# Second attention in two bursts of score units a pair, with the copy of V moved to ScalarE and its bias to GpSimd

## The chip, the cores and the metric

One Trainium2 chip, one of its cores. The metric is the device time of one launch in microseconds (us), the median of several runs. The engines named are TensorE (PE; its weight loads are PEld), VectorE (DVE), ScalarE (ACT), GpSimd (POOL) and SyncE (SP), which here only starts DMAs. Each runs its own list of instructions in order and waits on semaphores for the others.

## The reference

Four layers follow each other on x (4 batches, 512 tokens, 128 channels), each with a layer norm ahead and a residual sum behind: an attention of 16 heads of 8 channels, a channel mixing block, an attention of 16 heads of 64 channels, and the mixing block again. The change is in the second attention:

```python
QKV = inputs @ Wqkv_w.T + Wqkv_b              # 3 x 16 heads x 64
scores = jnp.einsum('bhqd,bhkd->bhqk', Q, K) / math.sqrt(HEAD_DIM)
scores = scores + mask[None, None]            # causal: no key behind its query
m = jnp.max(scores, axis=-1, keepdims=True)
z = jnp.exp(scores - m)
S = z / (jnp.sum(z, axis=-1, keepdims=True) + ghost.reshape(1, -1, 1, 1))
A = jnp.einsum('bhqk,bhkd->bhqd', S, V)
return A.transpose(0, 2, 1, 3).reshape(b, s, NHEAD * HEAD_DIM) @ Wo_w.T + Wo_b
```

With 512 tokens and tiles of 128 there are four query tiles; by the mask query tile i needs the keys of tiles 0 to i, that is (i+1) x 128 columns of scores.

## The kernel before

The program is five hand-written instruction lists, one for each engine, held together by semaphores. The second attention is a loop over 32 pairs of heads, 8 pairs for each of 4 batches (`step_b(n)` on each engine; p = n mod 8 is the place of a pair in its batch, written p0 to p7 here). The order in `step_b` is the order on that engine; there is no planner and no priority.

What a pair n does. **Score units.** `scores(n, i)` is one query tile for both heads: six matmuls (three passes of split fp32, two heads on the two halves of the rows), into PSUM banks 0 and 1 for even i, 2 and 3 for odd i. So unit i can start only when the exponentials of unit i-2 have read its banks (`wait(pe, c.s_exp, ...)`). **Maxima.** `maxima_b(n, i)` on VectorE masks the scores, writes them back and gives the row maxima. **Exponentials.** `exponentials_b(n, i)` on ScalarE. **Squares.** `turn_squares(n, i)` on VectorE transposes the exponentials in 32 x 32 squares; when the pair's four are done, 16 DMAs (12 issued by SyncE, 4 by ScalarE, `exchange`) swap the squares, so that keys lie on the partitions. **Values.** `all_values(n - 3)`: probabilities times V, three pairs behind the scores. **Division and output.** ScalarE copies the sums out (`keep_output_b`), GpSimd makes the reciprocals and widens them (`widen_reciprocals`), TensorE turns them, ScalarE copies them (`keep_reciprocals`), GpSimd multiplies (`divide_output`), TensorE applies the output weights one pair later (`output_product_b`).

Beside this each pair prepares the next. `project_next(n)` on TensorE makes q and k of pair n+1 in banks 7 and 5; ScalarE rounds them to the high half (`high`, semaphores `qb_hi`, `kb_hi`), VectorE takes the low half (`low`, semaphores `qb_lo`, `kb_lo`), and with that the banks are free. In p0, p1, p2 and p4 (`VALUE_STEPS`) TensorE then projects two blocks of V into banks 5 and 7, after waiting for those semaphores:

```python
if v % 2 == 0:
    pe.wait_ge(c.kb_lo, n + 2)
else:
    pe.wait_ge(c.qb_lo, n + 2)
```

and VectorE copies each out with the bias (`keep_values_b`, L1319, semaphore `vb_ok`). `project_next` of the next pair waits for these copies, since it writes the same banks. In p3, p5, p6 and p7 parts of the mixing block of an earlier batch stand in that place and begin with the same wait for `kb_lo` (L1065); its elementwise parts run on VectorE (statistics in p3 and p5, L435 and L438 in p4, L470 and L477 in p7, L1332 in p6).

The order within one pair before the change. TensorE: unit 0, next projections, unit 1, values, unit 2, V projection or mixing, unit 3, output product, reciprocals. VectorE: maxima 0, squares 3 of the pair before, maxima 1, low halves, squares 0, maxima 2, squares 1, copies of V, maxima 3, squares 2. ScalarE: high halves, exponentials 0 and 1, exchange, copy of the sums, exponentials 2, exchange, copy of the reciprocals, exponentials 3.

## Time and profile before

| | |
|---|---|
| median of 3 runs | 589.66 us (586.99, 589.66, 589.82) |
| the profiled execution | 586.81 us, of which 585.0 us are the span from first to last instruction |
| PE busy | 541.1 us, 92% |
| DVE busy | 506.4 us, 87% |
| ACT busy | 393.8 us, 67% |
| POOL busy | 293.6 us, 50% |

The profile's first part gives these shares over the whole span. The second attention runs from 243.11 us, where its first score matmul starts, to the last pair's, which starts at 544.61 us; the first attention lies before, the last two batches of mixing behind. In a timeline, matmuls are pipelined and their ends overlap the start of the next; what an instruction costs TensorE is therefore best read from start to start.

### The profile page before, as it was taken

Reading aid. Unit: us, or ns where it says so; the run is one execution under the profiler, and the core shown is the slowest. Engines: PE = TensorE matmul, PEld = TensorE weight load, DVE = VectorE, ACT = ScalarE, POOL = GpSimd, SP = SyncE. Lnnn points to the kernel's source line nnn. Section 1 sums busy time; section 2 is a strip of 40 time slices with the busy share of each in tenths; the row PEclk is TensorE's granted clock in tenths of the full one; section 3 lists DMA queues with packets and bytes.
Section 4 is the critical chain, followed back from the end, with each engine's and each line's share of the span. In section 5 each row is a group of like instructions: output and inputs, shape, how many; then the busy total and the mean of one; then the engine's idle time right before and its main releaser. Section 6 shows DMA issues by size and latency. Waiting matters only on the chain. (4 is left out here: it accounts for less than half of the span.)

```text
span 585.0 us, 11471 instructions
## 1 busy us (share of the span) xinstructions
PE 541.1 (92%) x3551; PEld 309.3 (53%) x3551; DVE 506.4 (87%) x1227; ACT 393.8 (67%) x993; POOL 293.6 (50%) x315
## 2 busy tenths in 40 slices
PE   6999999999999999778999999999999999999895
PEld 5534334433443444455566566566665656665573
DVE  4988898898889774599999999999999899999764
ACT  3058788788878776566687667686775776767622
POOL 6145769436424565210775436673548652536510
PEclk9989999999999799898999999999999999999999
DMA  5753211411511000036767676667675767585711
GB/s 148 241 179 109 90 56 53 130 37 37 180 37 38 1 1 1 2 105 166 198 165 180 168 193 175 163 163 188 169 191 136 202 153 206 155 222 139 210 32 36
DMA packets 39933, 73.92 MB, mean 126 GB/s; under 512 B 10048, under 2 KB 16576, under 8 KB 39744
## 3 DMA queue, kind: packets, MB, share of 16 engines
q1 hardware_dynamic: 33344, 59.91, 38.9%
q10 hardware_dynamic: 6528, 13.28, 7.1%
q8 instruction: 28, 0.46, 0.3%
q14 instruction: 33, 0.27, 0.2%
HBM read 12.47 MB, written 7.86 MB: 35 GB/s over the span
## 5 line engine op out<-in xcount | busy, mean ns | idle before, releaser
L1169 DVE TENSOR_REDUCE neg_max<-ps 128x1 f32<-128x512 f32 x256 | 161.4, 684 | 21.8 <-PE ps L762 20.3
L1495 ACT ACTIVATE probs<-ps 128x512 f32<-128x512 f32 x256 | 139.0, 609 | 39.4 <-PE ps L769 39.0
L1564 ACT ACTIVATE probs<-ps,neg_max_b 128x128 f32<-128x128 f32 (+3 forms) x256 | 133.0, 531 | 28.0 <-DVE neg_max_b L1262 27.1
L1262 DVE CUSTOM_DVE_ANT_0 ps<-ps,causal_mask 128x128 f32<-128x128 f32 (+3 forms) x256 | 118.0, 502 | 5.4 <-PE ps L906 5.2
L1272 DVE STREAM_TRANSPOSE probs<-probs 128x256 f32<-128x256 f32 (+1 forms) x124 | 104.0, 839 | 6.4 <-ACT probs L1564 6.4
L906 PE MATMUL ps<-stack 64*128 64x128 f32 (+3 forms) x768 | 93.4, 349 | 6.8 <-ACT probs L1564 6.6
L762 PE MATMUL ps<-stack,q_stack 32*128 32x512 f32 x256 | 79.2, 502 | 9.6 <-DVE neg_max L1169 8.2
L769 PE MATMUL ps<-q_stack,stack 32*128 32x512 f32 x256 | 81.5, 501 | 1.3 <-DVE xn_lo L1205 1.3
L906 PEld LDWEIGHTS ps<-stack 64*128 64x128 f32 x768 | 57.4, 185 | 42.3 <-ACT probs L1564 26.4
L762 PEld LDWEIGHTS ps<-stack,q_stack 32*128 32x128 f32 x256 | 31.1, 183 | 82.6 <-DVE neg_max L1169 56.9
L792 PE MATMUL ps<-probs,v_a 128*32 128x512 f32 x512 | 70.5, 623 | 4.0 <-ACT probs L1495 2.9
L1854 POOL TENSOR_TENSOR o_sb<-o_sb,pre 128x512 f32<-128x512 f32 x15 | 19.4, 1291 | 90.4 <-ACT pre L1572 90.4
L1564 ACT ACTIVATION_READ_ACCUMULATOR probs<-ps,neg_max_b 128x1 f32 x256 | 53.1, 208 | 0.0
L1793 POOL TENSOR_TENSOR inv_a<-o_tok,minus_one 128x16 f32<-128x16 f32 x15 | 43.7, 2910 | 13.2 <-ACT o_tok L1478 10.0
L947 PE MATMUL ps<-probs,v_b 128*64 128x512 f32 (+3 forms) x336 | 49.9, 439 | 0.0
L1839 POOL TENSOR_TENSOR inv_b<-den_b,minus_one 128x8 f32<-128x8 f32 x29 | 47.8, 1648 | 2.3
L1249 DVE SCALAR_TENSOR_TENSOR stack<-ps,bqkb,stack 128x512 fp32r<-128x512 f32 x64 | 45.0, 744 | 4.0 <-ACT stack L1551 4.0
L1551 ACT ACTIVATE stack<-ps,bqkb 128x512 fp32r<-128x512 f32 x64 | 41.0, 697 | 4.5 <-PE ps L348 4.5
L1854 POOL TENSOR_TENSOR a_chan<-a_chan,pre 128x512 f32<-128x512 f32 x14 | 19.5, 1392 | 44.6 <-ACT pre L1572 44.6
L1572 ACT ACTIVATE pre<-ps 128x512 f32<-128x512 f32 x29 | 17.3, 597 | 36.2 <-PE ps L927 36.2
L319 POOL TENSOR_SCALAR xn<-x_res,mean_var,rstd 128x128 f32<-128x128 f32 x52 | 40.7, 794 | 1.6 <-PE ps L339 0.6
L769 PEld LDWEIGHTS ps<-q_stack,stack 32*128 32x128 f32 x256 | 32.3, 184 | 7.8 <-ACT probs L1495 2.8
(179 smaller groups left out, 901.5 us busy)
## 6 DMA issues: line engine op xcount, KB each, us to landing
probs<-probs SPq DMA_DIRECT2D x252, 104.0 KB, 2.6
q_stack<-probs SPq DMA_DIRECT2D x120, 104.0 KB, 2.6
probs<-probs ACTq DMA_DIRECT2D x84, 104.0 KB, 2.7
q_stack<-probs ACTq DMA_DIRECT2D x40, 104.0 KB, 2.8
stack<-rows_k SPq DMA_DIRECT2D x15, 256.0 KB, 2.7
q_stack<-rows_q SPq DMA_DIRECT2D x15, 256.0 KB, 3.0
rows_k<-stack SPq DMA_DIRECT2D x13, 256.0 KB, 3.0
rows_q<-stack SPq DMA_DIRECT2D x12, 256.0 KB, 3.2
```

Of the source, the lines that this page charges most:

```text
L762: pe.matmul(n_slot("N", s, i, a), q_stack(s)[r, qt * P:(qt + 1) * P], k_stack(s)[r, :], start=True, stop=True).then_inc(c.n_ps, 1)
L769: pe.matmul(t_slot("T", n, a), k_stack(g)[r, kt * P:(kt + 1) * P], q_turned(g)[r, :], start=True, stop=True).then_inc(c.t_ps, 1)
L792: mm = pe.matmul(ps[BLK * j:BLK * (j + 1), 7, :], c.v_a[:, b % 2, kt, GROUP * (g % GROUPS) + j, :], probs(j, kt), start=(kt == 0), stop=(k ...
L906: mm = pe.matmul(ps[:, 2 * (i % 2) + a, 0:w], part(n, q_part)[rows, q], part(n, k_part)[rows, 0:w], start=(q_part, k_part) == (0, 2), stop ...
L947: mm = pe.matmul(out, c.v_b[:, kt, h * HD_B:(h + 1) * HD_B], turned(n)[:, :, first:first + P - kt * SQ], start=(kt == 0), stop=(kt == TILE ...
L1169: dve.tensor_reduce(c.neg_max[:, s % 2, j + a, qt:qt + 1], ps[:, n_bank(("N", s, i, a)), :], AX_X, ALU.max, negate=True).then_inc(c.n_free, 1)
L1249: dve.scalar_tensor_tensor(out=part(n, 2 * which + 1), in0=ps[:, bank, :], scalar=c.bqkb[:, which, n % PAIRS:n % PAIRS + 1], in1=part(n, 2 ...
L1262: dve.tensor_tensor_reduce(out=s, in0=s, in1=c.causal_mask[:, S - w:S], scale=-1.0, scalar=FLOAT_MAX, op0=ALU.add, op1=ALU.min, accum_out= ...
L1272: dve.transpose(to, p_rows(i).rearrange("p a (k g q) -> p a k g q", g=QUADS, q=SQ))\
L1495: act.activation(probs(j + a, kt), ps[:, t_bank(("T", n, a)), :], ACT.Exp, scale=SCALE_A)\
L1564: act.activation(p_rows(i)[:, a, :], ps[:, 2 * (i % 2) + a, 0:w], ACT.Exp, scale=-1.0, bias=c.neg_max_b[:, h, i:i + 1], accum_out=c.sum_b[ ...
L1839: pool.tensor_tensor(c.inv_b[:, n % 4, :, :], c.den_b[:], c.minus_one[:].rearrange("p (a b) -> p a b", a=1).broadcast_to([P, 2, TILES]), A ...
```

## The change

The four score units of a pair take the query tiles in the order 3, 0, 2, 1 (`TILE_OF`) instead of 0, 1, 2, 3. On TensorE units 0 and 1 stand together at the head of the pair, and units 2 and 3 together behind the values; the next projections and the values lie between the two. VectorE and ScalarE follow in that order: maxima 0 and 1, then the squares of units 2 and 3 of the pair before, then the low halves, then maxima 2 and 3 and squares 0 and 1. The high halves on ScalarE move behind the exponentials of units 0 and 1. The copy of V leaves VectorE: ScalarE copies it without bias (semaphore `vb_sb`), which frees the bank, and GpSimd adds the bias in SBUF one pair later (`vb_ok`).

```diff
+    TILE_OF = (3, 0, 2, 1)
...
             def scores(n, i):
-                w = (i + 1) * P
-                q = slice(i * P, (i + 1) * P)
+                w = (tile_of(i) + 1) * P
+                q = slice(w - P, w)
...
             def project_next(n):
-                wait(pe, c.vb_ok, values_before(n))
+                wait(pe, c.vb_sb, values_before(n))
...
                 scores(n, 0)
+                scores(n, 1)
                 if n == 0:
                     pe.wait_ge(c.oa_sb, STEPS)
+                    turn_batch(B - 1)
                 if n + 1 < ALL:
                     project_next(n)
-
-                scores(n, 1)
-                if n == 0:
-                    turn_batch(B - 1)
                 if n >= 3:
                     all_values(n - 3)
                 scores(n, 2)
+                scores(n, 3)
                 if p in VALUE_STEPS:
...
-                scores(n, 3)
                 if n >= 4:
                     output_product_b(n - 4)
...
@@ VectorE, step_b
                 maxima_b(n, 0)
+                maxima_b(n, 1)
                 if n >= 1:
+                    turn_squares(n - 1, 2)
                     turn_squares(n - 1, 3)
-                maxima_b(n, 1)
                 if n + 1 < ALL:
                     low(n + 1, 0, c.qb_hi, c.qb_lo)
                     low(n + 1, 1, c.kb_hi, c.kb_lo, 5)
...
+                maxima_b(n, 2)
+                maxima_b(n, 3)
                 if n < ALL - 1:
                     turn_squares(n, 0)
                     turn_squares(n, 1)
-                if p in VALUE_STEPS:
-                    for v in (0, 1):
-                        keep_values_b(values_before(n) + v)
...
@@ ScalarE
+            def keep_values_b(v):
...
+                act.activation(c.v_b[:, kt, half * S:(half + 1) * S], ps[:, value_bank(v), :], ACT.Copy)\
+                   .then_inc(c.vb_sb, 1)
...
-                if n + 1 < ALL:
-                    high(n + 1, 0, c.qb_ps, c.qb_hi)
-                    high(n + 1, 1, c.kb_ps, c.kb_hi, 5)
                 exponentials_b(n, 0)
                 exponentials_b(n, 1)
+                if n + 1 < ALL:
+                    high(n + 1, 0, c.qb_ps, c.qb_hi)
+                    high(n + 1, 1, c.kb_ps, c.kb_hi, 5)
...
                 exponentials_b(n, 2)
                 if n >= 1:
                     exchange(act, n - 1, 3, (2, 3))
+                exponentials_b(n, 3)
...
+                if p in VALUE_STEPS:
+                    for v in (0, 1):
+                        keep_values_b(values_before(n) + v)
                 if n >= 3:
                     keep_reciprocals(n - 3)
-                exponentials_b(n, 3)
@@ GpSimd
+            def bias_values(n):
...
+                    pool.wait_ge(c.vb_sb, v + 1)
+                    pool.tensor_tensor(c.v_b[:, kt, heads], c.v_b[:, kt, heads], c.bvb[:, heads], ALU.add)\
+                        .then_inc(c.vb_ok, 1)
...
                 if n >= 3:
                     widen_reciprocals(n - 3)
+                if (n - 1) % PAIRS in VALUE_STEPS:
+                    bias_values(n - 1)
```

The tail after the last pair follows the new order of the tiles (which transposes of the last pair wait for which exponentials); the instructions there stay the same.

TensorE in a pair p3 of the second attention, before, from the first values to the next pair's first projection. L906 is a score unit, L947 the values, L339 a layer norm's transposes, L973 the output product, L927 the reciprocals, L346 the next projection:

```order
L947 MATMUL ps<-probs,v_b 64x512 x2
L947 MATMUL ps<-probs,v_b 64x4x96 x2
L947 MATMUL ps<-probs,v_b 64x4x64 x2
L947 MATMUL ps<-probs,v_b 64x4x32 x2
L906 MATMUL ps<-stack 128x384 x6
L339 MATMUL ps<-ident,xn 128x128 x4
L906 MATMUL ps<-stack 128x512 x6
L973 MATMUL ps<-wob,a_chan 128x128 x4
L927 MATMUL ps<-ident,a_tok 128x128 x4
L906 MATMUL ps<-stack 128x128 x6
L346 MATMUL ps<-xn_hi,wb_hi 128x512
```

The same stretch of the same pair in the changed program, where the line numbers are 5 higher (L911 is a score unit, L952 the values):

```order
L952 MATMUL ps<-probs,v_b 64x512 x2
L952 MATMUL ps<-probs,v_b 64x4x96 x2
L952 MATMUL ps<-probs,v_b 64x4x64 x2
L952 MATMUL ps<-probs,v_b 64x4x32 x2
L911 MATMUL ps<-stack 128x384 x6
L911 MATMUL ps<-stack 128x256 x6
L339 MATMUL ps<-ident,xn 128x128 x4
L978 MATMUL ps<-wob,a_chan 128x128 x4
L932 MATMUL ps<-ident,a_tok 128x128 x4
L911 MATMUL ps<-stack 128x512 x6
L911 MATMUL ps<-stack 128x128 x6
L346 MATMUL ps<-xn_hi,wb_hi 128x512
```

The units of 384 and 256 columns now stand next to each other, and so do those of 512 and 128 at the head of the next pair.

VectorE in a pair of the second attention, before, from its first maxima to the low halves (L1262 maxima, L1272 squares, L1249 low halves of q and k):

```order
L1262 ISA ps,neg_max_b<-ps,causal_mask 128x128 [waits s_exp,s_ps]
L1262 ISA neg_max_b 128x1
L1262 ISA ps,neg_max_b<-ps,causal_mask 128x128
L1262 ISA neg_max_b 128x1
L1272 STREAM_TRANSPOSE probs<-probs 128x2x4x4x32 [waits s_exp]
L1262 ISA ps,neg_max_b<-ps,causal_mask 128x256 [waits s_ps]
L1262 ISA neg_max_b 128x1
L1262 ISA ps,neg_max_b<-ps,causal_mask 128x256
L1262 ISA neg_max_b 128x1
L1249 SCALAR_TENSOR_TENSOR stack<-ps,bqkb,stack 128x512 [waits qb_hi]
L1249 SCALAR_TENSOR_TENSOR stack<-ps,bqkb,stack 128x512 [waits kb_hi]
```

The same in the changed program (L1266 maxima, L1277 squares, L1253 low halves):

```order
L1266 ISA ps,neg_max_b<-ps,causal_mask 128x512 [waits s_exp,s_ps]
L1266 ISA neg_max_b 128x1
L1266 ISA ps,neg_max_b<-ps,causal_mask 128x512
L1266 ISA neg_max_b 128x1
L1266 ISA ps,neg_max_b<-ps,causal_mask 128x128 [waits s_ps]
L1266 ISA neg_max_b 128x1
L1266 ISA ps,neg_max_b<-ps,causal_mask 128x128
L1266 ISA neg_max_b 128x1
L1277 STREAM_TRANSPOSE probs<-probs 128x2x3x4x32 [waits s_exp]
L1277 STREAM_TRANSPOSE probs<-probs 128x2x2x4x32 [waits s_exp]
L1253 SCALAR_TENSOR_TENSOR stack<-ps,bqkb,stack 128x512 [waits qb_hi]
L1253 SCALAR_TENSOR_TENSOR stack<-ps,bqkb,stack 128x512 [waits kb_hi]
```

Ahead of the low halves stand now the longest maxima of the pair (512 columns) and two squares of 768 and 512 columns instead of one of 1024.

## Rows read from the trace of the kernel before

**Rows 1.** Windows: third batch; its pairs p1, p2; p3 to the next p0. Columns: first line.

```profile
core 0: us, PE busy (x) PEld busy (x) DVE busy (x) ACT busy (x) POOL busy (x), PEclk, DMA share, GB/s
397.38:476.12 78.74, 76.71 (x517) 49.53 (x516) 75.28 (x209) 55.80 (x165) 45.24 (x46) 1.00 0.68 175
407.78:427.16 19.38, 19.38 (x129) 12.60 (x128) 18.33 (x49) 13.21 (x40) 8.27 (x8) 1.00 0.69 180
427.16:486.51 59.35, 57.33 (x390) 36.92 (x389) 56.93 (x161) 42.60 (x125) 36.96 (x38) 1.00 0.67 173
```

**Rows 2.** Timeline of TensorE: start us, us, engine line op, tiles, count; one pair.

```profile
427.16 0.55 PE L906 MATMUL ps<-stack 64*128 64x128 f32 x6
427.64 0.50 PE L346 MATMUL ps<-xn_hi,wb_hi 128*128 128x512 f32 x1
...
429.26 0.62 PE L906 MATMUL ps<-stack 64*128 64x256 f32 x6
429.81 2.37 PE L947 MATMUL ps<-probs,v_b 128*64 128x512 f32 x16
432.11 0.79 PE L906 MATMUL ps<-stack 64*128 64x384 f32 x6
...
433.42 0.96 PE L906 MATMUL ps<-stack 64*128 64x512 f32 x6
```

**Rows 3.** Timeline of TensorE: the one place with two score units back to back.

```profile
259.11 1.25 PE L906 MATMUL ps<-stack 64*128 64x512 f32 x12
```

**Rows 4.** Waits in the third batch: engine line, waited for: us in total, times, longest.

```profile
PEld ps L906 <- ACT probs L1564: 5.3, 16, 0.7
...
PEld ps L346 <- DVE stack L1249: 1.9, 4, 1.0
...
PE ps L388 <- DVE stack L1249: 1.0, 1, 1.0
```

**Rows 5.** Groups of VectorE in the third batch: count, busy us, mean ns, idle before.

```profile
L1272 DVE STREAM_TRANSPOSE probs<-probs 128x768 f32<-128x768 f32 (+3 forms) x32 | 26.8, 838 | 1.5 <-ACT probs L1564 1.5
...
L1249 DVE SCALAR_TENSOR_TENSOR stack<-ps,bqkb,stack 128x512 fp32r<-128x512 f32 x16 | 11.2, 743 | 0.0
...
L1319 DVE TENSOR_TENSOR v_b<-ps,bvb 128x512 f32<-128x512 f32 x8 | 5.0, 663 | 0.0
...
L438 DVE SCALAR_TENSOR_TENSOR v_a<-v_a,mu,xt 128x512 f32<-128x512 f32 x1 | 1.8, 1777 | 0.0
...
L285 DVE BATCH_NORM_STATS2 stats<-x_res 128x6 f32<-128x128 f32 x8 | 1.7, 270 | 0.0
```

**Rows 6.** Timeline of VectorE: maxima of 512 columns, squares of 768, maxima of 128.

```profile
434.57 0.67 DVE L1262 CUSTOM_DVE_ANT_0 ps<-ps,causal_mask 128x512 f32<-128x512 f32 x1
...
435.80 0.97 DVE L1272 STREAM_TRANSPOSE probs<-probs 128x768 f32<-128x768 f32 x1
...
437.94 0.27 DVE L1262 CUSTOM_DVE_ANT_0 ps<-ps,causal_mask 128x128 f32<-128x128 f32 x1
```

**Rows 7.** Timeline of ScalarE: a DMA issue, exponentials of 512 and 128, high halves.

```profile
434.18 0.53 ACTq L631 DMA_DIRECT2D probs<-probs  x1
...
436.44 0.68 ACT L1564 ACTIVATE probs<-ps,neg_max_b 128x512 f32<-128x512 f32 x1
...
437.76 1.27 ACT L1551 ACTIVATE stack<-ps,bqkb 128x512 fp32r<-128x512 f32 x2
...
439.24 0.40 ACT L1564 ACTIVATE probs<-ps,neg_max_b 128x128 f32<-128x128 f32 x1
```

**Rows 8.** Page, part 5: a ScalarE copy out of PSUM, a GpSimd tensor_tensor.

```profile
L1572 ACT ACTIVATE pre<-ps 128x512 f32<-128x512 f32 x29 | 17.3, 597 | 36.2 <-PE ps L927 36.2
...
L1854 POOL TENSOR_TENSOR o_sb<-o_sb,pre 128x512 f32<-128x512 f32 x15 | 19.4, 1291 | 90.4 <-ACT pre L1572 90.4
```

**Rows 9.** Timeline of SyncE's queue: the exchanges of two pairs.

```profile
430.58 17.49 SPq L631 DMA_DIRECT2D probs<-probs  x24
```

**Rows 10.** Timeline of TensorE: the last pair's second score unit.

```profile
546.70 0.62 PE L906 MATMUL ps<-stack 64*128 64x256 f32 x6 [1.54 <-ACT probs L1564]
```

More of the change, by code:

```diff
@@ L1130, in _ @@
             for a in range(2):
-                for i in range(3):
+                for i in TILE_OF[:3]:
                     turn_last(i, 0, a)
+            for a in range(2):
                 turn_last(2, 2, a)
+                mm = turn_last(3, 2, a)
+            mm.then_inc(c.end_turned, 1)
             pe.wait_ge(c.s_exp, UNITS_OF_PAIR * ALL)
-            turn_last(3, 0, 0).then_inc(c.end_turned, 1)
-            turn_last(3, 0, 1).then_inc(c.end_turned, 1)
-            turn_last(3, 2, 0)
-            turn_last(3, 2, 1).then_inc(c.end_turned, 1)
+            turn_last(TILE_OF[3], 0, 0).then_inc(c.end_turned, 1)
+            turn_last(TILE_OF[3], 0, 1).then_inc(c.end_turned, 1)
             for a in range(2):
@@ L1270, in turn_squares @@
                     wait(dve, blocks_in(n), BLOCKS_IN * (n // 2))
-                to = squares(n).rearrange("p g (a s q) -> p a s g q", a=2, s=SLOTS)[:, :, bass.ds(i, i + 1, step=3), :, :]
-                dve.transpose(to, p_rows(i).rearrange("p a (k g q) -> p a k g q", g=QUADS, q=SQ))\
+                t = tile_of(i)
+                to = squares(n).rearrange("p g (a s q) -> p a s g q", a=2, s=SLOTS)[:, :, bass.ds(t, t + 1, step=3), :, :]
+                dve.transpose(to, p_rows(t).rearrange("p a (k g q) -> p a k g q", g=QUADS, q=SQ))\
                    .then_inc(c.squares_ok, 2)
@@ L1311, in keep_last @@
                 dve.tensor_copy(last_turned(which), ps[:, bank, :]).then_inc(c.end_dve, 1)
-            def keep_values_b(v):
-                kt, half = value_tile(v)
-                b = v // (2 * TILES)
-                dve.wait_ge(c.vb_ps, v + 1)
-                wait(dve, c.ob_ps, PAIRS * b if half else PAIRS * b - PAIRS // 2)
-                dve.tensor_tensor(c.v_b[:, kt, half * S:(half + 1) * S], ps[:, value_bank(v), :],
-                                  c.bvb[:, half * S:(half + 1) * S], ALU.add).then_inc(c.vb_ok, 1)
             def add_output_b(b):
@@ L1427, in _ @@
             divide_last(END)
-            keep_last(1, 0, 0)
-            keep_last(3, 5, 4)
+            keep_last(1, 5, 4)
+            keep_last(2, 0, 0)
             keep_last(5, 3, 3)
@@ L1554, in exponentials_b @@
             def exponentials_b(n, i):
-                w = (i + 1) * P
+                t = tile_of(i)
+                w = (t + 1) * P
                 if n == 0 and i == 0:
@@ L1563, in exponentials_b @@
                     act.wait_ge(c.s_max, UNITS_OF_PAIR * n + 2 * i + a + 1)
-                    act.activation(p_rows(i)[:, a, :], ps[:, 2 * (i % 2) + a, 0:w], ACT.Exp,
-                                   scale=-1.0, bias=c.neg_max_b[:, h, i:i + 1], accum_out=c.sum_b[:, h, i:i + 1])\
+                    act.activation(p_rows(t)[:, a, :], ps[:, 2 * (i % 2) + a, 0:w], ACT.Exp,
+                                   scale=-1.0, bias=c.neg_max_b[:, h, t:t + 1], accum_out=c.sum_b[:, h, t:t + 1])\
                        .then_inc(c.s_exp, 1)
@@ L1584, in keep_output_b @@
                    .then_inc(c.ob_sb, 1)
+            def keep_values_b(v):
+                kt, half = value_tile(v)
+                b = v // (2 * TILES)
+                act.wait_ge(c.vb_ps, v + 1)
+                wait(act, c.ob_ps, PAIRS * b if half else PAIRS * b - PAIRS // 2)
+                act.activation(c.v_b[:, kt, half * S:(half + 1) * S], ps[:, value_bank(v), :], ACT.Copy)\
+                   .then_inc(c.vb_sb, 1)
             def input_high_b(b, bank=7):
@@ L1674, in _ @@
             keep_reciprocals(END)
-            keep_last(2, 1, 1)
+            keep_last(3, 1, 1)
             keep_last(4, 2, 2)
@@ L1848, in widen_reciprocals @@
                                    .broadcast_to([P, TILES, 2, HD_B]), ALU.add).then_inc(c.wide_ok, 1)
+            def bias_values(n):
+                for v in (values_before(n), values_before(n) + 1):
+                    kt, half = value_tile(v)
+                    heads = slice(half * S, (half + 1) * S)
+                    pool.wait_ge(c.vb_sb, v + 1)
+                    pool.tensor_tensor(c.v_b[:, kt, heads], c.v_b[:, kt, heads], c.bvb[:, heads], ALU.add)\
+                        .then_inc(c.vb_ok, 1)
             def divide_output(n):
```

16 lines of the change are left out of this document (7 added, 9 removed).

## The prediction, made before the changed kernel was run

> **What bounds the kernel now.** I read first the windows of one batch [rows 1]: eight pairs take 78.74 us, TensorE is busy for 76.71 of them and VectorE for 75.28, at the full clock (1.00, the upper of its two levels, 2.4 GHz). ScalarE (55.80) and GpSimd (45.24) have room. So two engines are nearly full at once, and what relieves only one of them is soon stopped by the other. The split by place says where: in p1 and p2 TensorE has no idle time at all in 19.38 us while VectorE has 1.05; in the six pairs from p3 to the next p0 TensorE idles for 2.0 of 59.35 us and VectorE is busy for 56.93.
>
> The timeline of TensorE comes second [rows 2]: from start to start a unit of 128 columns costs 427.64 - 427.16 = 0.48 us, the next projections 1.62, the values 2.30. The waits third [rows 4]: TensorE's own waits are small, and the larger ones are for VectorE's low halves (L1249), one of 1.0 at the mixing product L388 in p5, others ahead of a projection (L346). VectorE's groups come last [rows 5].
>
> **TensorE: what the bursts save.** Each unit stands alone now and is entered from, and left to, matmuls that use the whole rows of the array. Once in the trace two units follow each other, and there 12 matmuls of 512 and 128 columns take 1.25 us [rows 3]; apart they take 0.96 and 0.55 [rows 2], together 1.51. Joining two units saves 0.26 us. A pair has two bursts: 0.52 us a pair, 4.16 a batch, 16.6 for 32 pairs. The unit work itself is the same, only its order changes. For the second burst (384 and 256 columns) no row exists; its units show the same start and end costs, so I take 0.26 as well; nothing saved there would halve the sum to 8.3.
> By the Trainium skill, TensorEngine Tiling (Array Packing), Key Properties, a change of the tiling mode drains TensorE, but a change of tile within a mode does not. By this rule the joined units of the row dropped two changes for 0.26 us, 0.13 each, while a pair goes from eight changes to five, since projections and values (128x128 and 128x64) still differ: 0.39 a pair and 12.5 us in all, where the rows give 16.6.
>
> **VectorE: what leaves and what moves.** The copies of V (L1319) go: 8 a batch, 5.0 us [rows 5], 1.25 in each of p0, p1, p2 and p4. That leaves 75.28 - 5.0 = 70.3 us a batch. The maxima and squares are the same instructions in another order.
> The order costs something. Ahead of the low half of k stood maxima of 128 columns, one square of 1024 and maxima of 256, about 2.3 us; now maxima of 512 (two of 0.59 and 0.64, from 434.57 to 435.80), of 128 (0.44, from 437.94) and squares of 768 and 512 (0.89 and 0.63) stand there, 3.2 us [rows 6]. The high halves that it needs now come behind four exponentials.
>
> I lay out one pair from its first score matmul at 0. TensorE: first burst 1.2, projections 1.6, values 2.3, second burst 0.79 + 0.62 - 0.26 - 0.07 = 1.1 [rows 2, 3] (0.07 is what a unit's busy time runs past the next start, 0.55 against 0.48); it stands at the V projection (or mixing) at 6.2 and waits there for the low half of k. VectorE starts at 1.0, when the 512 columns are there; its first maximum is out at 1.7, ScalarE starts at about 1.85, needs 1.32 for two exponentials of 512 (436.44 to 437.76), 0.7 for two of 128, and 1.27 for the high halves [rows 7], done at 4.5 and 5.1. VectorE is free at 4.2, waits 0.36 for the first, and needs 1.40 for both low halves: 6.0. So the margin at TensorE's wait is 0.2 us. Before it was 1.4: VectorE started at 0.6, had the low half at 4.3, and TensorE came for it at 5.7 (432.11 + 0.72 - 427.16 [rows 2]). From now on every delay of VectorE at a pair's start goes straight to TensorE.
>
> VectorE's pair is then 7.75 us of work plus the 0.36: 8.1. TensorE's floor is 9.2 in p0, p1, p2 (19.38/2 - 0.52 [rows 1]): no trouble there. From p3 on VectorE has extras: statistics in p3 and p5 (0.8 for four L285 and 0.4 behind them), L438, 1.8, with its partner and the residual in p4 [rows 5]. Over the six pairs from p3 to the next p0 its sum is 56.93 less two pairs' copies (2.5) plus six waits of 0.36 (2.2), that is 56.6 us. TensorE's is 59.35 - 6 x 0.52 = 56.2 with its present waits, 54.2 without. VectorE decides: 57 with a little for the wait at the start of the stretch. The batch becomes 57 + 18.3 = 75.3 us.
>
> **ScalarE and GpSimd.** The two copies cost ScalarE 2 x 0.6 [rows 8] in four pairs of eight; it has 23 us idle in a batch [rows 1], so the work is hidden, but not its place. In the layout the maxima of unit 2 begin at 6.0 and its exponentials end at 7.8; two DMA issues of 0.53 or more [rows 7] stand between these and unit 3's, which end at 9.5; the copies end at 10.6. TensorE asks for the bank at 9.2 + 1.2 = 10.4. That is 0.2 to 0.3 late in p1, p2 and p3 (in p5 VectorE's delay covers it): 0.7 a batch, and the batch is 76.0.
> The bias adds, two instructions as L1854 at 1.3 us [rows 8], come on GpSimd behind the widened reciprocals, 2.6 us in four pairs where it idles for more than that, and the values that need them come at least a pair later: nothing.
> What they do to VectorE is bounded from both sides. L438, whose inputs are all in SBUF, takes 1.78 us where the same operation with one input in PSUM (L1249) takes 0.74 [rows 5]; that is 1.04 for one meeting with GpSimd, or 16.6 us if one met every pair of bias adds (16). The other end is nothing: the 16 low halves of a batch average 0.743 us although GpSimd works for 45 of the 78.7 us [rows 1, 5].
> The Trainium skill, SBUF — State Buffer, section SBUF: two separate sides, states that VectorE with two SBUF inputs and a GpSimd instruction exclude each other for a whole instruction. By this rule the bias adds could block only such operations, and p1, p2, p3 and p5, where they run, have none beside them; by the row's end it is 16.6. I take nothing.
>
> **DMA.** SyncE's twelve issues a pair take 17.49/2 = 8.7 us [rows 9] with one wait in between; their start, behind the last squares, moves from about 3.4 to 4.3 us into the next pair. The values come two pairs later. A stretch of pairs under 8 us would be stopped here, and none is.
>
> **Ends.** The opening pair turns a batch of the first attention earlier, behind VectorE's division: 0.6 lost. The last pair has a wait of 1.54 [rows 10] for exponentials that the new order covers with the values: 1.5 gained.
>
> **The sum.** 78.74 - 76.0 = 2.7 us a batch, 4 x 2.7 = 10.8; the first three pairs have no values and lose waits, and the last batch has fewer extras on VectorE, together 1.3; the ends 0.9: 13.0 us. From the profiled execution, 586.81, that is 573.8 us; the median of the runs lies 2.85 higher, 589.66, and the same difference gives 576.7. I forecast 576.5.
>
> **Rivals.**
> 1. TensorE alone decides. VectorE has 70.3 us of work in a batch; if its delay in p3 to p0 is taken up by the idle time of p1 and p2, the batch is 78.74 - 4.16 = 74.6, or 72.6 with the waits gone as well. For it: VectorE's total has room. Against it: the margin of 0.2 at each wait. Four batches and the ends give 17.5 to 25.5 us: 564 to 572.
> 2. The bursts do not come together: the second unit of a burst waits for exponentials of unit 3 of the pair before, which end at 9.5 where TensorE comes at 10. If that is missed by half a microsecond in most pairs, the 0.52 are gone, and only VectorE's relief in the six pairs remains: 583 to 589, within 0.5% or little faster. TensorE shows 16 waits for exponentials a batch already, 5.3 us on the weight loads [rows 4].
> 3. ScalarE becomes the bound by its place in the loop. `project_next` waits for copies that are last in ScalarE's row; behind it hang the high halves, the low halves and the next scores. It decides from 0.8 us beyond my layout, since 16 pairs x 0.8 are the whole gain. A second pair of DMA issues on that path (1.2 us) would make it 16 x 1.2 = 19 us lost, 596 us. For it: four more issues and four units in a row on an engine that runs in order. Against: it idles for 30% of a batch.
>
> **Chances.** The forecast's case, 572 to 583, 0.54; rival 1, 0.22; rival 2, 0.14; rival 3, 0.10. A measurement of this kernel can tell about 0.5%, 3 us. Faster takes the first two and a third of rival 2: 0.81; same, the rest of it and a little of rival 3: 0.11; slower 0.08. Range: 566 to 587, which leaves out the best end of rival 1 and most of rival 3.
>
> **What would show it.** Twelve score matmuls in a row in about 1.2 us, twice a pair. Pairs p1 and p2 at 9.2 to 9.5 us. In p4, p5, p6 and p0 waits of TensorE for the low halves that are longer than now, 0.3 to 1.6 us, and VectorE without idle time from p3 to p0. Waits of `project_next` for ScalarE's copies under 0.4 us. The transposes at their old times. The forecast is wrong if TensorE's waits for VectorE vanish (rival 1), or if the largest new wait is for ScalarE (rivals 2 and 3).

## The result and the profile after

The changed kernel takes 583.36 us (median of 12 runs, 578.63 to 588.45) against 589.57 before: 0.989 of it, with a 95% interval from 0.985 to 0.993. Run once more it gave 581.24 against 588.92, 0.989 (0.984 to 0.995). So 6 to 8 us were gained where 13 were forecast: the direction is right, the size about half. A few executions of a kernel run over 1.5% longer than its fastest one, at a lower granted clock; they are left out of every ratio here, and the profiles of `only_copy` and `best3` below are of such executions, so that stretches at the full clock are read from them and not whole times.

The first attention, whose code is the same, ends between 239 and 250 us in the profiles of all kernels here, so a whole time compares badly with another from one execution. I therefore cut the second attention by the first score matmul of pairs 0, 8, 16, 24 and 31 (the traces' starts of L906 before, L911 after), and count the end from there to the span's end. Two executions of each kernel, in us:

| stretch | before | before, again | changed | changed, again | change of the means | forecast |
|---|---|---|---|---|---|---|
| pairs 0 to 7 | 75.53 | 76.41 | 76.69 | 77.23 | +1.0 | about -2.7 |
| pairs 8 to 15 | 78.74 | 78.72 | 76.50 | 76.52 | -2.2 | -2.7 |
| pairs 16 to 23 | 78.74 | 78.73 | 76.11 | 76.12 | -2.6 | -2.7 |
| pairs 24 to 30 | 68.49 | 68.48 | 68.04 | 66.92 | -1.0 | about -3.4 |
| pair 31 to the end | 40.41 | 40.47 | 39.56 | 39.96 | -0.7 | -1.5 |
| sum | 341.9 | 342.8 | 336.9 | 336.8 | -5.6 | -13.0 |

(The forecast's 1.3 for the first three pairs and the last batch is put half to each here, and its 0.6 lost at the opening to the first line: -2.7 - 0.65 + 0.6.) The repeating batches came as forecast, to half a microsecond each. What is missing lies in the first batch and the last, and in the end.

The windows of the changed kernel: the third batch, its p1 and p2, and p3 to the next p0, in the columns of [rows 1]:

```profile
399.48:475.59 76.11, 72.97 (x517) 50.52 (x516) 69.82 (x201) 59.42 (x174) 54.90 (x54) 1.00 0.71 180
409.37:428.04 18.67, 18.31 (x129) 13.05 (x129) 16.24 (x45) 15.26 (x46) 13.21 (x12) 1.00 0.74 188
428.04:485.48 57.44, 54.70 (x389) 37.49 (x389) 53.59 (x157) 43.63 (x127) 41.66 (x42) 1.00 0.71 178
```

TensorE's busy time fell by 3.7 us a batch, VectorE's by 5.5, but the batch by 2.6: both engines idle now where they did not, 3.1 and 6.3 us. The timeline of TensorE in p2 answers to [rows 2, 3]: two bursts of twelve, with the waits of one pair.

```profile
418.79 1.25 PE L911 MATMUL ps<-stack 64*128 64x512 f32 x12
420.15 0.50 PE L346 MATMUL ps<-xn_hi,wb_hi 128*128 128x512 f32 x1
...
421.74 2.38 PE L952 MATMUL ps<-probs,v_b 128*64 128x512 f32 x16
424.05 1.15 PE L911 MATMUL ps<-stack 64*128 64x384 f32 x12
425.12 0.50 PE L346 MATMUL ps<-wb_hi,xn_hi 128*128 128x512 f32 x1
```

TensorE's waits in the same batch (engine line, waited for: us in total, times, longest; small ones are left out by the view), to be laid beside [rows 4]:

```profile
PE ps L346 <- DVE stack L1253: 1.0, 2, 0.5
PE ps L346 <- DVE xn_lo L1328: 0.7, 1, 0.7
PE ps L911 <- ACT probs L1554: 0.5, 1, 0.5
PE ps L339 <- DVE stack L1253: 0.4, 1, 0.4
PE ps L346 <- ACT v_b L1582: 0.4, 2, 0.3
```

Three kinds stand side by side: VectorE's low halves, ScalarE's exponentials of unit 3 inside the first burst, and ScalarE's copies of V behind it. I added up how far the distances between the starts of matmuls exceed what they are without a wait (about 0.23 inside the first burst, 0.20 behind it and before the V projection or mixing) over pairs 8 to 23 of the same profile. A batch has 0.94 us inside the first burst, 1.49 behind it (0.75 of it the copies of V in p1 to p3, the rest L1328 in p7), and 1.87 for low halves behind the second burst. This sum is used below.

VectorE's groups in that batch (count, busy us, mean ns, idle before), beside [rows 5]:

```profile
L1253 DVE SCALAR_TENSOR_TENSOR stack<-ps,bqkb,stack 128x512 fp32r<-128x512 f32 x16 | 11.3, 747 | 2.4 <-ACT stack L1540 2.4
...
L438 DVE SCALAR_TENSOR_TENSOR v_a<-v_a,mu,xt 128x512 f32<-128x512 f32 x1 | 0.8, 754 | 0.0
```

### The profile page after: what moved, and what is told of

The parts are those of the page before. It is cut to its first block and busy times, and to the rows that moved or that the text cites. A ratio compares the mean times of both kernels' runs of the same rounds, so it can differ in the third digit from the quotient of the medians.

```text
span 583.2 us, 11503 instructions
## 1 busy us (share of the span) xinstructions
PE 533.6 (91%) x3551; PEld 315.0 (54%) x3551; DVE 484.3 (83%) x1195; ACT 407.3 (70%) x1025; POOL 332.6 (57%) x347
## 5 line engine op out<-in xcount | busy, mean ns | idle before, releaser
L1554 ACT ACTIVATE probs<-ps,neg_max_b 128x512 f32<-128x512 f32 (+3 forms) x256 | 132.1, 527 | 51.1 <-DVE neg_max_b L1266 47.7
L1266 DVE CUSTOM_DVE_ANT_0 ps<-ps,causal_mask 128x512 f32<-128x512 f32 (+3 forms) x256 | 117.7, 522 | 14.9 <-PE ps L911 14.3
L1277 DVE STREAM_TRANSPOSE probs<-probs 128x1024 f32<-128x1024 f32 (+1 forms) x124 | 97.1, 821 | 0.0
L911 PE MATMUL ps<-stack 64*128 64x512 f32 (+3 forms) x768 | 81.2, 337 | 6.0 <-ACT probs L1554 6.0
L797 PE MATMUL ps<-probs,v_a 128*32 128x512 f32 x512 | 72.4, 638 | 4.0 <-ACT probs L1484 2.9
L911 PEld LDWEIGHTS ps<-stack 64*128 64x128 f32 x768 | 60.5, 185 | 28.0 <-ACT probs L1554 12.8
L1253 DVE SCALAR_TENSOR_TENSOR stack<-ps,bqkb,stack 128x512 fp32r<-128x512 f32 x64 | 45.3, 747 | 17.2 <-ACT stack L1540 17.2
L1859 POOL TENSOR_TENSOR v_b<-v_b,bvb 128x512 f32<-128x512 f32 x32 | 40.2, 1279 | 25.5 <-ACT v_b L1582 25.5
L952 PE MATMUL ps<-probs,v_b 128*64 128x512 f32 (+3 forms) x336 | 50.1, 440 | 0.5 <-issue 0.5
L1866 POOL TENSOR_TENSOR o_sb<-o_sb,pre 128x512 f32<-128x512 f32 x15 | 20.3, 1356 | 45.3 <-ACT pre L1562 45.3
L319 POOL TENSOR_SCALAR xn<-x_res,mean_var,rstd 128x128 f32<-128x128 f32 x52 | 43.1, 841 | 2.0 <-PE ps L339 1.0
L952 PEld LDWEIGHTS ps<-probs,v_b 128*64 128x64 f32 x336 | 22.5, 137 | 30.5 <-issue 27.1
L1759 POOL CAST max_cols<-neg_max 128x16 fp32r<-128x16 f32 x16 | 3.8, 239 | 61.4 <-DVE neg_max L1173 61.4
```

The source lines that it names most:

```text
L797: mm = pe.matmul(ps[BLK * j:BLK * (j + 1), 7, :], c.v_a[:, b % 2, kt, GROUP * (g % GROUPS) + j, :], probs(j, kt), start=(kt == 0), stop=(k ...
L911: mm = pe.matmul(ps[:, 2 * (i % 2) + a, 0:w], part(n, q_part)[rows, q], part(n, k_part)[rows, 0:w], start=(q_part, k_part) == (0, 2), stop ...
L952: mm = pe.matmul(out, c.v_b[:, kt, h * HD_B:(h + 1) * HD_B], turned(n)[:, :, first:first + P - kt * SQ], start=(kt == 0), stop=(kt == TILE ...
L1253: dve.scalar_tensor_tensor(out=part(n, 2 * which + 1), in0=ps[:, bank, :], scalar=c.bqkb[:, which, n % PAIRS:n % PAIRS + 1], in1=part(n, 2 ...
L1266: dve.tensor_tensor_reduce(out=s, in0=s, in1=c.causal_mask[:, S - w:S], scale=-1.0, scalar=FLOAT_MAX, op0=ALU.add, op1=ALU.min, accum_out= ...
L1277: dve.transpose(to, p_rows(t).rearrange("p a (k g q) -> p a k g q", g=QUADS, q=SQ))\
```

## The experiments

My theory after the first comparison: in the repeating batches the accounting held, and the shortfall is made of waits at the two ends of the second attention, where other waits bind. The rivals I set against it: the bursts save less than counted; the copies of V on ScalarE cost more; or VectorE's wait for ScalarE's high halves is the price. Each run was compared with the kernel before on the same chip.

**The two halves of the change, each alone.** `only_copy` is the kernel before with ScalarE's copies and GpSimd's bias; `only_order` has the bursts, with VectorE's copies behind the squares of units 0 and 1.

ScalarE's row in `only_copy` against the kernel before, and the two rows of `only_order` against the changed kernel that show the difference (ScalarE loses the copies, VectorE has them):

```diff
+                if p in VALUE_STEPS:
+                    for v in (0, 1):
+                        keep_values_b(values_before(n) + v)
                 if n >= 3:
                     keep_reciprocals(n - 3)
                 exponentials_b(n, 3)
```

```diff
-                    wait(pe, c.vb_sb, values_before(n))
+                    wait(pe, c.vb_ok, values_before(n))
...
-                if p in VALUE_STEPS:
-                    for v in (0, 1):
-                        keep_values_b(values_before(n) + v)
                 if n >= 3:
                     keep_reciprocals(n - 3)
```

> The change's second half alone: ScalarE copies V ahead of the exponentials of unit 3 and GpSimd adds the bias, while the score units stand in the old order, two of them apart. The steady batch of before is 78.7 us (first score product of pair 16 to that of pair 24), of the changed kernel 76.5. My account (VectorE is what decides in p3 to p0, and eight copies of V leave it, 5.0 us a batch): about half of the change's steady gain comes without the bursts, a batch of 77.2 to 78.2, 584 to 587 us in all, because TensorE still pays for the units that stand apart. Rival 'the bursts are the whole gain': 78.7 a batch or a little more, since ScalarE's copies delay its exponentials, 589 to 592 us. Rival 'the copies are the whole gain': 76.5 a batch, 583 us.

> The change's first half alone: the score units stand in two bursts a pair with query tiles 3 and 0, then 2 and 1, while VectorE still copies V and adds its bias, behind the squares of units 0 and 1; neither ScalarE nor GpSimd touches V. My account: the bursts save TensorE 0.5 us a pair, but VectorE keeps its 5.0 us of copies a batch and decides four to five pairs of eight, so little of it shows: a batch of 77.7 to 79.5, 586 to 592 us. Rival 'the bursts are the whole gain': 76.5 a batch, 583 us. Rival 'a burst needs the copies gone': VectorE's copies now stand where TensorE's values wait for them, above 80 a batch, over 595 us.

Measured: 585.61 us, 0.990 (0.985 to 0.995), batches of 77.74 and 77.79; and 591.10 us, 1.002 (0.998 to 1.005), batches of 78.33 and 78.38. One half gains 1.0 us a batch, the other 0.4, both together 2.2 to 2.6. In `only_copy` the whole gain is one pair: p5 falls from 10.24 to 9.15, since the mixing no longer waits 1.0 for VectorE [rows 4]. In p1 and p2 nothing is gained, as its window shows: TensorE has no idle time in 19.39 us, as before [rows 1].

```profile
414.21:433.60 19.39, 19.39 (x129) 12.59 (x128) 16.11 (x45) 15.39 (x44) 13.25 (x12) 1.00 0.69 179
```

In `only_order` the waits of TensorE in the third batch show where the bursts went: the mixing in p5 waits 1.4 us for the low half, more than before.

```profile
PE ps L388 <- DVE stack L1253: 1.4, 1, 1.4
PE ps L346 <- DVE stack L1253: 1.0, 2, 0.5
```

So in a batch neither half is the gain by itself: each relieves one of two engines, and the other stops it. That was the forecast's main point. The times of a launch don't show it as well: `only_copy` (0.990) can't be told from the changed kernel (0.989).

**Only TensorE put back.** `units_apart` is the changed kernel with units 1 and 3 moved back behind the projections.

```diff
                 scores(n, 0)
-                scores(n, 1)
...
                 if n + 1 < ALL:
                     project_next(n)
+                scores(n, 1)
...
                 scores(n, 2)
-                scores(n, 3)
...
+                scores(n, 3)
                 if n >= 4:
                     output_product_b(n - 4)
```

> The changed kernel with TensorE alone put back: score unit 1 stands behind the next pair's projections again and unit 3 behind the projection of V or the mixing, so that no two units of scores stand side by side; the order of tiles, and the work of VectorE, ScalarE and GpSimd, are those of the changed kernel. My account: 0.26 us for each of two bursts a pair is lost again where TensorE decides, and later second units hold up VectorE's maxima elsewhere: a batch of 77.5 to 79.5 instead of 76.5, 587 to 593 us. Rival 'the bursts saved nothing, what was gained came from VectorE alone': 76.5 a batch, 583 us.

Measured: 617.03 us, 1.047 (1.042 to 1.053), batches of 84.6 and 84.2. The expectation missed by 5 us a batch. The timeline of VectorE in p1 of the third batch shows why; it now starves in the middle of a pair, waiting for scores:

```profile
427.62 0.30 DVE L1267 CUSTOM_DVE_ANT_0 ps<-ps,causal_mask 128x128 f32<-128x128 f32 x1 [1.00 <-PE ps L911]
...
433.27 0.43 DVE L1267 CUSTOM_DVE_ANT_0 ps<-ps,causal_mask 128x256 f32<-128x256 f32 x1 [1.27 <-PE ps L911]
```

It idles 2.39 of 10.47 us there. My reading is that VectorE, ScalarE and the projections' low halves form a ring with TensorE, and that a late second unit goes once around it; no run tests the ring by itself. The run says that the order of all engines belongs together; it does not price the joining of units. That price is read from pairs in which TensorE has no idle time in either order: p1, p2 and p3 take 9.69, 9.70 and 8.68 in `only_copy` and 9.07, 9.10 and 8.06 in `dma_late` below (pairs 9 to 11), 0.60 to 0.62 a pair for two bursts.

**ScalarE's DMA issues.** In the changed kernel two exchange DMAs stand on ScalarE between the exponentials of unit 2 and those of unit 3. Its timeline at pair 24, and TensorE's at the start of pair 25:

```profile
484.19 1.61 ACTq L636 DMA_DIRECT2D q_stack<-probs  x1
485.90 0.47 ACT L1554 ACTIVATE probs<-ps,neg_max_b 128x256 f32<-128x256 f32 x1 [1.54 <-DVE probs L1277]
...
486.81 1.08 ACT L1582 ACTIVATE v_b<-ps 128x512 f32<-128x512 f32 x2
```

```profile
485.48 0.96 PE L911 MATMUL ps<-stack 64*128 64x512 f32 x6
486.97 0.55 PE L911 MATMUL ps<-stack 64*128 64x128 f32 x6 [0.53 <-ACT probs L1554]
487.94 0.51 PE L346 MATMUL ps<-xn_hi,wb_hi 128*128 128x512 f32 x1 [0.42 <-ACT v_b L1582]
```

One issue took 1.61 us; most take 0.5 to 0.9. ScalarE's exponential began when the issue ended, the burst was broken by 0.53, and the projections waited another 0.42 for the copies of V. `dma_late` moves both issues behind the exponentials of unit 3, the copies of V and the copy of the reciprocals; `dma_mid` moves them only behind the exponentials.

```diff
                 exponentials_b(n, 2)
-                if n >= 1:
-                    exchange(act, n - 1, 3, (2, 3))
                 exponentials_b(n, 3)
...
                 if n >= 3:
                     keep_reciprocals(n - 3)
+                if n >= 1:
+                    exchange(act, n - 1, 3, (2, 3))
```

> The changed kernel with ScalarE's two exchange DMAs of a pair issued behind the exponentials of unit 3, the copies of V and the copy of the reciprocals, instead of ahead of them. My account of part of the shortfall: a DMA issue on ScalarE takes 0.5 us and once took 1.6 in the last batch, all of it ahead of the exponentials that TensorE's next scores and values wait for; behind them it delays nothing at once: 0.2 to 0.4 us less in p1 to p4, 1 to 2 us a batch at most, 578 to 582 us. Rival 'the exponentials of unit 3 have slack, TensorE's waits are for VectorE': no change, 583 us. Rival 'the exchange is late then': the mixing and the output's reciprocals wait for the landing (two us after the issue), 585 to 592 us.

> The changed kernel with ScalarE's two exchange DMAs of a pair issued directly behind the exponentials of unit 3, but still ahead of the copies of V and of the reciprocals (dma_late had them behind those as well). It separates two delays that dma_late removed together. My account: TensorE's wait inside the first burst (0.64 us in p4, 0.1 to 0.2 in p0 and p6, 0.4 to 0.8 in pairs 3, 25 and 27) is for exponentials 3 and goes; its wait behind the burst (0.2 to 0.33 us in p1, p2, p3) is for the copies of V, which end no earlier than before, and stays. A batch of 75.9 to 76.3, the median 578 to 581. Rival 'the DMA issue itself is what the copies wait for, and it is cheaper where no semaphore is waited on': both waits go and it equals dma_late, 0.979 of before.

Measured: `dma_late` 577.49 us, 0.979 (0.974 to 0.984); `dma_mid` 581.18 us, 0.988 (0.982 to 0.994), no better than the changed kernel as far as these times can tell. The added-up waits separate the two delays as expected: inside the first burst 0.94 goes to nothing in both; behind it 1.49 goes to 0.09 in `dma_late` and only to 1.25 in `dma_mid` (batches of 76.44 and 75.64). In the repeating batches `dma_late` is worth little, 76.50 to 75.82 and 76.11 to 76.14: TensorE then comes earlier to the low halves and waits there, 4.03 us a batch instead of 1.87. A part of that is a new delay on VectorE. Its L477 in p7 takes 1.40 us, since GpSimd's product L1866 has begun before it, and 0.69 in the changed kernel and in `dma_mid`, where L477 begins first; VectorE goes from it without a pause to the next pair's maxima. The 0.7 that p7 gains (9.32 to 8.64) is lost again in p0 (9.89 to 10.60). No run separates this from TensorE's coming earlier. TensorE's waits of `dma_late` in its third batch:

```profile
PE ps L346 <- DVE stack L1253: 2.7, 3, 1.4
PE ps L339 <- DVE stack L1253: 1.1, 2, 0.8
```

The gain is at the ends: pairs 0 to 7 take 75.13 and pairs 24 to 30 take 66.13, 1.6 to 2.1 and 0.8 to 1.9 less than in the two profiles of the changed kernel. Pair 3 falls from 9.42 to 8.68. The one profile of `dma_mid` has ends nearly as short (75.81 and 66.02), though its launch times show no gain; so the ends don't tell the two edits apart, only the waits behind the first burst do.

**VectorE's wait for the high halves.** `high_early` puts ScalarE's high halves of q and k between the exponentials of units 0 and 1; `best2` has that and the late DMAs.

```diff
                 exponentials_b(n, 0)
-                exponentials_b(n, 1)
                 if n + 1 < ALL:
                     high(n + 1, 0, c.qb_ps, c.qb_hi)
                     high(n + 1, 1, c.kb_ps, c.kb_hi, 5)
+                exponentials_b(n, 1)
```

> The changed kernel with ScalarE's high halves of q and k between the exponentials of units 0 and 1 instead of behind both. It takes away VectorE's wait for them (2.4 us a batch) at the price of exponentials 1 that end 1.3 us later. My prediction charged 0.36 us a pair for that wait: then a batch falls from 76.3 to 74.5 to 75.8, 577 to 582 us. Rival 'VectorE has the time in most pairs, and TensorE's values wait for exponentials 1 instead': a batch of 77 to 79, 585 to 592 us.

> The exchange DMAs of ScalarE behind the exponentials of unit 3 (dma_late, 577.5 us in its own comparison, 0.979 of before) together with the high halves between exponentials 0 and 1. If VectorE is what now decides in p7 and p0, where dma_late left TensorE waiting 1.4 us for the low half of q, both gains add: a batch of 74.5 to 75.5, 571 to 576 us. Rival 'one wait only takes the other's place': no better than dma_late, 577 to 580 us.

Measured: 578.39 us, 0.983 (0.978 to 0.988), batches of 75.49 and 75.18; and 573.07 us, 0.974 (0.969 to 0.978), batches of 74.83 and 74.44. In `high_early` TensorE's waits for low halves are gone (1.87 to 0.07 a batch); in `best2` the one line left in its third batch is a new one, the second burst's second unit waiting for exponentials 1:

```profile
PE ps L911 <- ACT probs L1554: 1.7, 3, 1.0
```

The two edits alone take 0.3 and 1.0 us from a batch of 76.3 (mean of two), together 1.7: that fits a TensorE that waits for two engines and, with one of them early, waits for the other.

**The opening, the half clock, and a repeat.** `after_again` is the changed kernel unaltered, `before_again` the kernel before. `open_only` moves one turning product of pair 0 back; `fill` adds eight products that nothing reads to each of pairs 0 to 2. The edits of these two in turn:

```diff
-                    turn_batch(B - 1)
                 if n + 1 < ALL:
                     project_next(n)
+                if n == 0:
+                    turn_batch(B - 1)
```

```diff
                 if n >= 3:
                     all_values(n - 3)
+                else:
+                    for _ in range(8):
+                        pe.matmul(ps[:, 4, :], c.wb_hi[:, 0:P], c.xn_hi[:], start=True, stop=True)
```

> The changed kernel once more, beside the runs below. My account of the shortfall: the steady batches hold the forecast (76.1 and 76.5 us from pair 8 to 16 to 24) and what is missing lies outside them, part of it in accidents of one execution (stretches of TensorE at half clock in the first attention and in pairs 0 to 3, one DMA issue of 1.6 us on ScalarE in the last batch). Then in this second execution the steady batches stand within 0.5 us of 76.3, while the start of the second attention (246.3), pairs 0 to 8 (76.7) and 24 to 31 (68.1) come out differently by 1 us or more, and the median stays at 581 to 585 us. Rival 'the loss is built into the changed code': all three repeat within 0.5 us.

> The kernel before once more, to see what its first pairs do in another execution. In the first profile pairs 0 to 8 took 75.53 us with one stretch of TensorE at half clock between pair 0 and pair 4, in two profiles of the changed kernel 76.69 and 77.23 with two and three such stretches. Theory 'these stretches come by chance in either kernel': the second profile of before has one to three of them and pairs 0 to 8 take 74 to 77 us, while the steady batches repeat at 78.7. Rival 'the changed order brings them': again one or none, and 73.5 to 75.6.

> The changed kernel with the one turning product of the first attention's last batch behind the projections in pair 0 again. The prediction put 0.6 us on it; in the changed kernel TensorE waits 1.8 us there for VectorE's division. My account: the 1.8 us are mostly covered, since in pairs 0 to 2, which have no values yet, TensorE waits for VectorE's low halves anyway (1.5 us in pairs 1 and 2): pair 0 takes 8.4 to 8.6 at full clock instead of 9.1, and the median moves by 0.5 us, no more than can be measured. Rival 'the whole 1.8 is lost': 1.5 to 2 us less.

> The changed kernel with eight products of 512 columns that nobody reads, put on TensorE in each of pairs 0, 1 and 2 where later pairs have the values of an earlier one. It tests whether the half-clock stretches in pairs 0 to 3 (3.4 us each at 261.7 and 275.4 in the changed kernel) come from TensorE's being less busy while there is nothing to multiply yet: then no granted clock of half stands between pair 0 and pair 4, pairs 0 to 8 take 74 to 76 us instead of 76.7, and the time falls by 1 to 3 us. Rival 'the half clock there is an accident, and the added products only cost their 1.9 us a pair where TensorE decides': pairs 0 to 8 take 77 to 80 us, 583 to 588 in all.

The repeat of the changed kernel is in the table: steady batches equal to 0.02 us, the start of the second attention at 249.19, the last pairs 1.1 us shorter, since there an issue of 1.6 us is not in pair 24. Pairs 0 to 7 differ by 0.5, not by the 1 us expected. The repeat of before (583.68 us in its one run) shows two stretches at the lower level of the clock, 1.2 GHz, between pairs 0 and 4, where the first profile had one; 3.4 us each, one of them in these windows:

```profile
247.58:252.40 4.82, 3.50 (x25) 2.34 (x24) 4.82 (x16) 3.94 (x13) 2.90 (x3) 1.00 0.01 2
252.90:256.10 3.20, 2.63 (x6) 1.84 (x6) 3.04 (x8) 1.23 (x4) 0.00 (x0) 0.51 0.84 234
```

TensorE had been busy for 3.50 of 4.82 us ahead of it. The profiles of the changed kernel have two and three such stretches in pairs 0 to 4 (two of the three follow on each other in pair 0), `best2`, `best3` and `high_early` one, `fill` one (in pair 0, none after). A pair with one is longer by 1 to 2 us: pair 3 of the changed kernel takes 10.94 with one and 9.42 without. Both kernels have them, so I can't lay their difference to the change, nor exclude a part of it. `fill` gave 584.43 us, 0.989 (0.985 to 0.994): no gain over the changed kernel, and its pairs 0 to 7 take 77.56, as its rival said. Whether fewer stretches gave something back that the added products cost again, one profile can't say.

`open_only` gave 582.26 us, 0.991 (0.987 to 0.995), no change against the changed kernel. TensorE's timeline in its pair 0 shows the wait of 1.8 for the division gone to 0.16, and 1.86 in its place further on (the pair took 10.4 us, with a stretch at half clock, so that the 8.4 to 8.6 expected at full clock can't be read):

```profile
246.14 0.63 PE L819 MATMUL ps<-ident,a_tok 128*128 128x128 f32 x4 [0.16 <-DVE a_tok L1186]
246.70 1.15 PE L911 MATMUL ps<-stack 64*128 64x384 f32 x12
249.71 0.80 PE L346 MATMUL ps<-wb_hi,xn_hi 128*128 128x512 f32 x1 [1.86 <-DVE stack L1254]
```

**All three edits together.** `best3` is `best2` with the edit of `open_only`.

> The three edits together: exchange DMAs of ScalarE behind the copies of V, high halves between exponentials 0 and 1, and the turning product of pair 0 behind the projections. Two of them gave 573.1 us (0.974 of before). Expected: 0.970 to 0.974, 571.5 to 573.5 us; batches of 74.3 to 75.2 as without the third edit. Rival 'the exponentials 1 that now end later meet the turning product and pair 0 grows': 574 to 575.

Measured: 571.94 us, 0.971 (0.963 to 0.978). Batches of 74.83 and 74.47, and pair 0 at 8.25 instead of 9.55 in `best2`, both at the full clock: with the low halves early, the opening's wait is worth something. This beats both kernels, by 17 to 19 us the one before. That it beats `best2` is within the intervals.

## Where the prediction held and where it failed

**Held.** Twelve score matmuls in a row in 1.25 and 1.15 us; p1 and p2 at 9.42 and 9.25 (9.2 to 9.5 forecast); the copies of V 0.2 to 0.33 us late in p1, p2 and p3 (0.2 to 0.3 forecast, 0.75 a batch against 0.7); p3 to the next p0 in 57.44 us (57); the batch 76.1 to 76.5 (76.0). The bursts save 0.60 a pair where TensorE never idles, against 0.52 taken. By the Trainium skill, TensorEngine Tiling (Array Packing), Key Properties, a change of the tiling mode drains TensorE, and a change of tile alone does not. Three changes fewer would have been 0.39 by the prediction's price; the measured 0.60 is nearer the rows' 0.52 and above both, and no run prices one change by itself. The added bias cost nothing that a batch shows: the 32 bias adds take 1.27 to 1.30 us each. VectorE's L438, at 1.78 in [rows 5], takes 0.75 now, and L477 0.69 instead of 1.69. In that batch before, GpSimd's product L1854 was under way when each of them began; now VectorE begins first, and it is GpSimd's L1866 beside L477 that takes longer, 1.61 instead of 1.29. This agrees with the Trainium skill, SBUF — State Buffer, section SBUF: two separate sides, by which a VectorE operation with two SBUF inputs and a GpSimd operation that reads SBUF exclude each other for the whole instruction of the one that starts first. No bias add met L438 or L477, so what one would do to them is not shown here.

None of the rivals came as a whole: TensorE's waits for VectorE did not vanish (rival 1), ScalarE became no bound (rival 3), and rival 2 came in some pairs only. The measured 583.36 lies just outside the 572 to 583 of the forecast's case and inside the 583 to 589 of rival 2, whose reason (the 0.52 gone in most pairs) the repeating batches contradict.

**The step that failed: the sum.** It took one batch's 2.7 us four times, and added 1.3 for the first three pairs and the last batch because "the first three pairs have no values and lose waits", without a row of those pairs. They kept most of their waits. Without values, 2.3 us of TensorE's work are missing between the bursts, while VectorE's chain to the low half is as long as ever. TensorE's timeline in pair 1, before and in the changed kernel's second profile:

```profile
255.25 0.79 PE L906 MATMUL ps<-stack 64*128 64x384 f32 x6 [0.92 <-ACT probs L1564]
257.51 0.50 PE L346 MATMUL ps<-wb_hi,xn_hi 128*128 128x512 f32 x1 [1.47 <-DVE stack L1249]
```

```profile
263.64 1.32 PE L911 MATMUL ps<-stack 64*128 64x384 f32 x12 [0.51 <-ACT probs L1554]
266.37 0.50 PE L346 MATMUL ps<-wb_hi,xn_hi 128*128 128x512 f32 x1 [1.40 <-DVE stack L1253]
```

The 1.47 for VectorE is still 1.40, and 0.51 of the 0.92 for ScalarE is left too. Pair 1 went from 8.30 to 8.03, pair 0 from 8.51 to 9.09 (the 0.6 forecast), and pair 3 from 8.39 to 9.42 at full clock. In pair 3 the first burst breaks, as the same profile shows:

```profile
276.74 0.97 PE L911 MATMUL ps<-stack 64*128 64x512 f32 x6 [0.28 <-ACT probs L1554]
278.35 0.55 PE L911 MATMUL ps<-stack 64*128 64x128 f32 x6 [0.64 <-ACT probs L1554]
279.32 0.49 PE L346 MATMUL ps<-xn_hi,wb_hi 128*128 128x512 f32 x1 [0.42 <-ACT v_b L1582]
```

So pairs 0, 1 and 3 lost 1.3 us together, 0.6 of it forecast, where the same places of a repeating batch gained 1.2. This first batch is 3.7 of the 7.4 us that are missing. The rest of the 3.7 can't be laid to one cause: pair 2 has a stretch at half clock in both profiles of the kernel before (10.35 and 9.97), the changed kernel has its stretches in other pairs.

**Mis-sized: the last batch.** It has fewer extras on VectorE, but VectorE was not alone what bound it then. TensorE waited 2.25 us for exponentials inside first bursts in pairs 24 to 31, against 0.95 in a repeating batch, in both profiles, mostly in pairs 27, 28 and 30, in pair 25 of one and pair 31 of the other. That is rival 2's mechanism, to which the prediction gave 0.14 as an all-or-nothing case: it decides in a few pairs and not in the others. The layout, with two DMA issues of 0.53, had unit 3's exponentials end at 9.5 and TensorE come at 10, so the forecast's case charged nothing for this wait. With `dma_late` the 2.25 are 0.03, and pairs 24 to 30 take 0.8 to 1.9 less. The last batch is 2.4 of the 7.4; these waits are about half of it. The 0.65 that were put here for fewer extras did not show either: with the waits gone, pairs 24 to 30 of `dma_late` take 2.4 less than before, not 3.4.

**Mis-sized: the end.** The wait of 1.54 [rows 10] went to almost nothing, but the last pair's values come earlier than what they read. TensorE's timeline before and now:

```profile
555.04 2.38 PE L947 MATMUL ps<-q_stack,v_b 128*64 128x512 f32 x16 [0.73 <-issue]
```

```profile
545.47 2.37 PE L952 MATMUL ps<-probs,v_b 128*64 128x512 f32 x16 [0.47 <-issue]
...
553.21 2.37 PE L952 MATMUL ps<-q_stack,v_b 128*64 128x512 f32 x16 [1.43 <-issue]
```

0.70 and 0.47 were given back there: 0.7 gained instead of 1.5. The view doesn't name what released these two, but ScalarE's timeline points to it: in the program the values wait there for the copy of the reciprocals (semaphore `r_sb`), and each time they begin 0.10 us after that copy ends. ScalarE's copy, before and now:

```profile
554.34 0.60 ACT L1572 ACTIVATE pre<-ps 128x512 f32<-128x512 f32 x1 [0.84 <-PE ps L927]
```

```profile
544.74 0.63 ACT L1562 ACTIVATE pre<-ps 128x512 f32<-128x512 f32 x1
...
552.51 0.60 ACT L1562 ACTIVATE pre<-ps 128x512 f32<-128x512 f32 x1
```

Before, ScalarE stood idle until TensorE's transposes were done; now the copy stands in its list behind the exponentials of unit 3, as part of the change, and starts 0.7 us after the transposes. No run moves that copy by itself. The remaining 0.5 us of the 7.4 are the two repeating batches.

**Half right: "VectorE decides p3 to p0".** The length held (57.44 for 57), the reason only in part. VectorE was to be busy without idle time; it was busy for 53.59 us and idle for 3.85. L438 and L477 were 1.0 us shorter each, which the sum had not counted, so that the length came out is in part luck. The waits for low halves came at p4, p6 and p0, 0.5 to 0.9 us each (0.3 to 1.6 forecast), but p5 had none. TensorE's waits were split between ScalarE and VectorE, and only when ScalarE's were gone (`dma_late`) did TensorE wait for VectorE alone, in a batch 0.3 us shorter. The 0.36 a pair that VectorE was said to wait for ScalarE is 2.4 us a batch in its groups above (0.30 in eight pairs), and `high_early` shows that it was worth 1.0 of a batch.

## What to carry to other kernels

A saving read from a repeating stage holds for that stage; the first and the last repetitions need their own lines in the sum, with the waits of their own rows, since work that is missing there is cover that is missing. When two engines are nearly full, measure a change as a whole: here its halves gave 1.0 and 0.4 us a batch and together 2.4. On an engine that runs in order, place DMA issues behind the activations that another engine waits for, and behind all of them: moved behind the first group only, they gained nothing that the launch times show.

## What the runs showed of the hardware that was not expected

A DMA issue on ScalarE usually takes 0.5 to 0.9 us, but up to six of the 124 in a profile took 1.0 to 2.5 (1.61 at 484.19 above; 2.46 the longest, in `dma_late`; `high_early`, `only_copy` and `units_apart` had none). Why is open. The view names VectorE as the releaser of the exponential behind the issue of 1.61 (1.54 <-DVE), though that issue ended 0.1 us before the exponential began; the issue, not the label, fits the start; `dma_late` and `dma_mid`, with the issues moved, have no such break.
